# Dealing sampled-attention sums one half at a time inside the second half of a self-attention, with four gathers fewer issued there

## What was changed

In `self1b` each of the halves 16, 17 and 18 gets its own start: head 1, head 6 and head 11, with six pieces to a head. Before, 16 and 17 followed one another from head 4, the scores of 18 came in heads 13 and 14 and all the rest of 18 in head 15. GpSimd issues 8 instead of 12 gathers of half 21 in `self1b`; the other 32 instead of 28 are issued in the last stage (L2185).

```diff
-    BEGUN, SOON = 12, 24
+    BEGUN, SOON = 8, 24
...
+        prompt, prompt_weights = {}, {}
+        for head, n in ((1, 16), (6, 17), (11, 18)):
+            pieces, weights = spread(head, (0, 1, 1, 2, 2, 3), (n,))
+            prompt.update(pieces)
+            prompt_weights.update(weights)
         own(1, "1b", positions(1, part=1, smp=smp, done=(19,)), part=1, smp=smp, beside=beside_own_b,
-            **three(4, (0, 1, 1, 2, 2, 3), 13, 16))
+            sums=prompt, weigh=prompt_weights)
```

## The computation

```python
loc_x = jnp.mod(ref + off + loc, sign_lens[:, None, None, None])   # 5 places per head and query
i0 = jnp.floor(ix).astype(jnp.int32)
i1 = i0 + 1
sk = 0.5 * (w0 * _gather_pad0(Kh, i0) + w1 * _gather_pad0(Kh, i1))
sv = 0.5 * (w0 * _gather_pad0(Vh, i0) + w1 * _gather_pad0(Vh, i1))
scores = jnp.einsum('bhqd,bhqkd->bhqk', Qh / math.sqrt(HD), sk)
attn = jax.nn.softmax(scores, axis=-1)
ctx = jnp.einsum('bhqk,bhqkd->bhqd', attn, sv)
```

## Where the time went without the edit

| | before |
|---|---|
| time, median of 3 runs | 3874.55 us (3874.27 to 3877.42) |
| profiled execution | 3861.83 us |
| its span | 3860.0 us |
| TensorE busy | 3349.2 us (87%) |
| VectorE busy | 2294.8 us (59%) |
| GpSimd busy | 1369.7 us (35%) |
| gathers (L518) | 1280, 1007 ns each |

### Its profile

How to read it: one execution, slowest core, us unless ns; L and a number is a source line. 1 busy time by engine, 2 the same in 40 slices (tenths; PEclk the granted TensorE clock), 3 DMA queues, 4 the chain that set the end, 5 groups by cost and what they waited for, 6 DMA issues and landing times. The chain is left out here.

```text
span 3860.0 us, 40022 instructions
## 1 busy us (share of the span) xinstructions
PE 3349.2 (87%) x13568; PEld 1893.5 (49%) x13568; DVE 2294.8 (59%) x3962; ACT 1313.7 (34%) x1694; POOL 1369.7 (35%) x1381
## 2 busy tenths in 40 slices
PE   8999699999799899869999969989859638796876
PEld 6777444444578644334444447863323213343344
DVE  4342466666443466568889846657858744554552
ACT  2111055555420055405555532004415303141332
POOL 1111100000000000035777724764354777776740
PEclk9999799999899899969999989999979868898986
DMA  6444612221331322053444235334244363212210
GB/s 205 143 158 138 137 34 50 49 49 20 104 135 44 112 56 52 28 128 74 105 105 104 71 113 179 97 100 128 67 137 100 86 166 81 74 56 81 64 38 14
DMA packets 337825, 355.10 MB, mean 92 GB/s; under 512 B 207904, under 2 KB 215008, under 8 KB 337264
## 3 DMA queue, kind: packets, MB, share of 16 engines
q1 hardware_dynamic: 269232, 210.17, 20.5%
q0 software_dynamic: 55168, 136.70, 12.5%
q10 hardware_dynamic: 13248, 5.95, 0.6%
HBM read 255.91 MB, written 96.76 MB: 91 GB/s over the span
## 5 line engine op out<-in xcount | busy, mean ns | idle before, releaser
L518 POOL DMA_INDIRECT smp_rows<-table,smp_idx x1280 | 1288.9, 1007 | 1069.1 <-issue 434.8
L1289 DVE TENSOR_REDUCE cross_mx<-cross_ps_a 128x1 f32<-128x512 f32 x846 | 552.1, 686 | 229.5 <-PE cross_ps_a L1129 208.7
L1254 ACT ACTIVATE cross_p<-cross_ps_b 128x1024 f32<-128x1024 f32 x512 | 496.5, 1021 | 386.8 <-PE cross_ps_b L1152 379.2
L1141 PE MATMUL cross_ps_o<-cross_p,cross_v 128*33 128x512 f32 x2048 | 490.2, 600 | 0.0
L1129 PE MATMUL cross_ps_a<-cross_kst,cross_qst 96*128 96x512 f32 x846 | 344.9, 468 | 62.5 <-DVE cross_oT L1346 51.7
L743 POOL IOTA self_pos_i<- 128x640 int32 x1 | 1.6, 1620 | 885.6 <-POOLq L86 885.6
L1129 PEld LDWEIGHTS cross_ps_a<-cross_kst,cross_qst 96*128 96x128 f32 x846 | 148.7, 198 | 301.7 <-issue 148.3
L1152 PE MATMUL cross_ps_b<-cross_qst,cross_kst 97*128 97x512 f32 x1024 | 286.4, 402 | 0.7 <-ACT cross_p L1254 0.3
L1141 PEld LDWEIGHTS cross_ps_o<-cross_p,cross_v 128*33 128x33 f32 x2048 | 98.0, 110 | 251.1 <-issue 244.0
L1152 PEld LDWEIGHTS cross_ps_b<-cross_qst,cross_kst 97*128 97x128 f32 x1024 | 191.5, 191 | 54.8 <-issue 12.1
L1289 DVE TENSOR_REDUCE self_mx<-self_ps_a 128x1 f32<-128x512 f32 x227 | 147.6, 686 | 83.1 <-PE self_ps_a L1129 76.6
(11 more groups left out here) (471 smaller groups left out, 5887.8 us busy)
## 6 DMA issues: line engine op xcount, KB each, us to landing
smp_rows<-table,smp_idx POOLq DMA_INDIRECT x1280
table<-proj_kv POOLq DMA_DIRECT2D x32, 512.0 KB, 8.8
cross_kst<-k_hi SPq DMA_DIRECT2D x64, 256.0 KB, 5.4
moe_raw<-in_L_ffn_W_experts SPq DMA_DIRECT2D x16, 1024.0 KB, 5.3
v<-proj_vo POOLq DMA_DIRECT2D x8, 1056.0 KB, 5.8
cross_v<-v SPq DMA_DIRECT2D x32, 264.0 KB, 6.8
proj_x<-in_ctxT SPq DMA_DIRECT2D x8, 1024.0 KB
k_hi<-proj_kh POOLq DMA_DIRECT2D x8, 1024.0 KB, 4.8
```

The costliest lines, as they stand in the source:

```text
L518: pool.indirect_dma_start(self.rows[u][:, s, :], None, table, bass.IndirectOffsetOnAxis(self.idx[u][:, s:s + 1], 0)).then_inc(self.gathere ...
L1141: mm = pe.matmul(ps_o[u % 2][64 * i:64 * i + V1, :], v[u][:, s if KT == 1 else 2 * s + i, :], p[s % PR][:, i * HALF:(i + 1) * HALF], start ...
L1254: act.activation(p[s % PR][:, :], ps_b[s % 2][:, :], ACT.Exp, scale=SCALE).then_inc(exp_done[s % 2], 1)
L1289: dve.tensor_reduce(mx[:, a, i:i + 1], ps_a[i][:, :], X, ALU.max).then_inc(a_free[i], 1)
```

## Expected

GpSimd's gathers were taken to bound the kernel where the change acts. Both arms meeting about 24 us before the old barrier, less about 1 us in the last stage, gave 3851 us, 8 times in 10 between 3844 and 3860.

## Timing with the edit

Run time went down by 1.0%.

The changed kernel takes 3834.8 us (median of 4 runs, 3827.8 to 3841.1) against 3874.4 us for the kernel before (4 runs, 3868.0 to 3877.4): a ratio of 0.9899, 95% interval 0.9878 to 0.9921. The two intervals share the stretch 0.9917 to 0.9921, which is 31 to 32 us.

The account below looks back on a forecast made before the run.

Parts of the forecast that it names:

- Half 16, begun three heads earlier, is summed 30 us sooner: In the block, half 16 dealt from head 1 instead of 4 starts 30.0 us earlier and is done near 2934 us.
- Half 17 follows at 11.4 us a head, and half 18 is done five heads later still, near 3048 us: In the block, half 17 is done near 2991 us, half 18 near 3048; gathers of 20 run 3048 to 3100 us.
- Twelve pieces of half 18, moved into full heads, cost 3 us: Twelve pieces leave the light last head for full heads, some 3 us; sampling places are ready near 3108 us.
- Gathers and stores end together, 24 us before the old barrier: At the block's end, gathers end near 3110 us, stores a few us after 3108; both about 24 us before the old barrier.
- The four gathers moved cost about 1 us in the last stage: Four gathers cost 5 us at the last stage's head, but TensorE is then at its long product: about 1 us finally.

## Looking back

### Why the prediction was right in its mechanism and too small in its size

The main cause is shown: the sums of the sampled halves end sooner, so the two row buffers come free sooner and GpSimd's gathers, which bounded the block, start sooner. Take as the block the time from VectorE's first instruction in `self1b` to its first in the last stage. With the new dealing alone, and still 12 gathers of half 21 in it, the block fell from 288.5 to 261.7 us; the four gathers fewer took it to 257.0 us. Most of the dealing's part comes from halves 16 and 17: with 8 gathers the block took 283.7 us with the old dealing, 261.1 us with 16 and 17 alone dealt anew, and 257.0 us with half 18 too. The heads themselves did not get faster (196.2 and 195.9 us in two traces of before, 195.3 and 196.3 us in two of after). What went is VectorE's wait for the rows of half 19 (10.9 to 0.25 us) and its wait for the barrier (24.5 to 4.7 us).

The forecast was 3851 us, between 3844 and 3860; measured were 3834.8 us, 9 us below the range. Point by point:

- *Half 16, begun three heads earlier, is summed 30 us sooner.* Right. GpSimd's gathers for half 18, which wait for it, started 112.6 us into the block before (2964.31 - 2851.69) and 82.2 us after (2944.24 - 2862.05).
- *Half 17 follows at 11.4 us a head, and half 18 is done five heads later still, near 3048 us; only then can the gathers of half 20 start.* This is the step that failed: both halves were done sooner than forecast. The starts of the three halves lie 54.65 us apart, 10.9 us a head: a half fills four heads and puts only two pieces in its fifth, which runs at the pace of a head without sums (9.99 us). And half 18 ends in the last two heads, which are short (7.1 and 6.2 us, where full ones take 10.5 to 11.6), so its sums took 42.57 us, where those of half 16 took 47.45 (2895.96 to 2943.41) and the forecast reckoned with 49. They ended 185.8 us into the block (3047.84 - 2862.05), where the forecast has 196.3 (3048 - 2851.69). Of these 10.5 us, the pace makes 4.7 us (twice 57.0 - 54.65) and the two short heads 4.9 us (47.45 - 42.57). The buffer of half 18 was thus free before GpSimd had issued half 19, and half 20 followed without a wait at 188.0 us. That is 8.4 us sooner; GpSimd ended 7.1 us sooner than forecast (251.2 against 258.3 us). With half 18 alone put back to where the kernel before had it, GpSimd did wait for it, 5.5 us, and the block was 4.1 us longer.
- *Twelve pieces of half 18, moved into full heads, cost 3 us.* The size was nearly right, the sum was not. Half 18 put back shortened the heads to 193.6 us from 195.3 to 196.3, so the pieces do cost some 2 us. But giving 16 and 17 their own heads won as much back, so the heads stayed as long as before, and the sampling places were ready 252.3 us into the block (VectorE's wait for the barrier starts at 3114.35 us), not 256.3. This term counts too: had only the gathers come sooner, the places, with the 4.7 us from them to the next stage, would have ended the block near 261 us.
- *Gathers and stores end together, 24 us before the old barrier.* They do end together, but 31 us before it. Without any gather of half 21 in the block it lasts 257.9 us: GpSimd's last gather then ends 16.6 us ahead of the next stage, 11 us more than where it sets the end, and the stores of the places set it.
- *The four gathers moved cost about 1 us in the last stage.* Half 23 did wait 6.4 us longer there in the first traces (4.9 and 11.3 us), but no cost can be told from the scatter: over eight traces that stage took 718.8 to 720.3 us with 12 gathers in the block, 715.4 to 719.7 with 8, and 720.3 with none.

The block thus fell by 31 us where 23 to 24 were forecast for the whole kernel; that is 7 us of the miss of 16 us, and most of the 9 us by which the range failed. The rest need not be the change: the kernel before took 3874.4 us in the first comparison, and 3866.6 and 3864.2 us (13 and 7 runs, on two chips) in the later ones. Repeated, the change gained 27.1 us, a ratio of 0.9934 (0.9917 to 0.9950), against 0.9899 (0.9878 to 0.9921) at first; the block's 31 us lie at the edge of both intervals. How much of the 39.6 us gained at first was scatter between executions stays open.

A gather's record must be read with care. The Trainium skill, page "Perfetto Trace Analysis", section "DMA Instruction — SWDGE (GPSIMD)", says that the record of such a transfer ends when its descriptors are written and not when its data has landed. The traces agree: in the kernel before, the last gather record of half 19 ends at 3067.55 us (3066.60 + 0.95) and VectorE, held up for those rows, starts at 3069.15 us, 1.6 us later.

```profile
3066.60 0.95 POOL L518 DMA_INDIRECT smp_rows<-table,smp_idx  x1 [0.30 <-issue]
```

### What to carry to other kernels

Where a slow issuer of gathers fills a ring of two buffers, deal the consumer's work so that each buffer is finished as early as possible, the last one too; here that took 26.8 us off a block of 288.5 us without taking any work away. To forecast it, follow every buffer by itself: when its sums end at the pace of the places where they really lie, light and short ones included, and then whether the issuer or the buffer is late. Move work over a barrier only until the two chains that end there are level; here that was four gathers, worth 4.7 us, and eight more brought nothing.

### What the runs showed of the hardware that was not expected

The instructions ahead of `self1b` are the same in all eight traces, yet its block began at 2851.7 to 2854.0 us in four of them and at 2859.8 to 2862.6 us in the other four. Neither the kernel nor the chip alone decides it: the two traces of the kernel before lie 8.1 us apart, and the four traces of edits, taken on one chip, fall into both groups. Between the two traces of before the difference is nearly all in TensorE's busy time: from 900 to 1322 us it was busy for 396.1 us in the first and 398.8 us in the second, with 1732 matmuls in both, and from 2592 to 2851 us for 197.3 us (granted clock 0.86) and 203.1 us (0.84), with 736 in both; that makes 8.5 us. In the last stage, the stretch from half 24 to half 25 took 55.0 us at a granted clock of 0.90 in the first trace of before and 52.6 us at 0.96 in the second. These clocks are means over stretches at full and at half speed, the two levels that the traces record; what decides from one execution to the next how long each is granted, these runs do not show.

Most gathers take GpSimd 0.95 us of record and 0.30 us of idle time ahead of it, 1.25 us from one to the next, but with the slow ones among them the mean was 1.29 us (132 gathers in 170.3 us) before and 1.32 us (48 in 63.2 us) in the last stretch of after.
